# Two heads in adjacent words, an earlier layernorm and a key tile moved forward in a fused transformer block

## The chip, the cores and the metric

The kernel runs on 1 core of one Trainium2 chip. It is timed in device microseconds for one launch. A core has five engines with queues of their own: TensorE (PE, with its weight loads shown apart as PEld), VectorE (DVE), ScalarE (ACT), GpSimd (POOL) and SyncE (SP, which here only issues DMAs). They order their work among each other by semaphores alone.

## The reference

One block of a small transformer on 8 sequences of 256 tokens and width 192, 12 heads of 64. Token 0 has no place in the grid; tokens 1 to 255 stand in a grid of 17 rows by 15 columns.

```python
h = embed(x) * sqrt(192) + positions                      # (8, 256, 192)
y = layernorm(h)
q, k, v = split(y @ qkv_w.T)                              # 12 heads of 64
iv, ih = clip(dv, -14, 14) + 15, clip(dh, -14, 14) + 15   # 0 where either token is token 0
attn = softmax((q @ k.T + einsum(q, tab_kv[iv] + tab_kh[ih])) / 8)
out = attn @ v + einsum(attn, tab_vv[iv] + tab_vh[ih])
h = h + out @ proj_w.T + proj_b
h = h + gelu(layernorm(h) @ in_weight.T + in_bias) @ out_weight
```

## The kernel before, in words

A sequence is called a batch. Everything is fp32, split into a high part (rounded to the matmul's format) and a low part (the rest), so that a product is the sum of three matmuls: high by high, low by high, high by low.

**Order of the work.** The 8 batches run one after the other, each in 12 steps, one per head (`plan`, L44). A step of batch b holds b's own attention and, as fillers, side tiles of batch b+1 ("front": x, q, k, a, b, v) and of batch b-1 ("tail": c0, r1, c1, o); r0 is b's own. The order is written out by hand in `plan`, and every engine follows it in its own program. In each even step PE does the scores of two heads (a pair r), then in every step `turn_p` (transposes the probabilities of the head two steps back), `values` (three steps back), then the side tiles. Each side tile fills one of four PSUM banks in turn, so it waits until the tile four places earlier has been moved out.

**The front of a batch.** `normalise` (DVE, L810) writes the layernormed tokens into `hn`; the x tile transposes them on PE (L987, L989); ACT and DVE split the result into `x_hi` and `x_lo`. The q and k tiles multiply these with the weights (`project`, L992), each tile two pairs of heads with 256 columns each; ACT copies the bank to the high part (L573), DVE subtracts for the low part (L600 for q, L175 for k). In the k tiles a further matmul of two columns (L1001, `key_t0` by `at_0`) adds the relative term of token 0 to its key.

**Relative terms of the keys.** For the queries of one grid row (tiles a, 17 rows, 5 to a tile) or one grid column (tiles b, 15 columns, 5 to a tile) the table slice is the stationary operand (34 or 30 columns) and the queries of the 6 pairs are the moving one: `rel_keys` (L1053), three matmuls per row or column, of 15 x 6 = 90 or 17 x 6 = 102 columns. In SBUF `q_hi` and `q_lo` lie as [128, 6 pairs, 256 tokens], and `of_row` and `of_column` make the pair the innermost dimension, so neighbouring columns of the matmul lie 1 KB apart. ACT moves the results to `rel_stage`, SP's DMAs (L445) spread them into `rel_whole`, POOL splits that into `rel` (L501, L175), and `scores` (L1021) adds it by a fourth matmul. In `scores` q and rel are the stationary operands, [64, 128 queries], read contiguously; two heads of a pair run in the two halves of the array at once.

**Probabilities of head h.** DVE takes the maxima (L839), ACT the exponentials with their sums (L677), DVE inverts the sums (L844), POOL scales (L524), PE transposes (L1031), ACT and DVE split (L686, L175), PE multiplies with the values (L1044 to L1046), ACT moves the two parts out (L693, L695). At the start of a batch DVE runs `normalise` for the next batch before the maxima:

```python
for s, tl in enumerate(steps):
    if s == 0 and b.exists(1) and b.exists(-1):
        normalise(b.after(1), filled["x"], hn_ready)
    if s % 2 == 0:
        maxima(b, s)
        maxima(b, s + 1)
```

Ahead of batch 0 stand the loads, the embedding, the split of the weights and the front of batch 0 (`FIRST_FRONT`, another order of tiles); behind batch 7 the feed-forward part.

Of the kernel before, what the change touches and what calls it, by code (L numbers as in the profile page):

```python
# [43 lines left out]
def plan(with_tail, with_front):  # L44
# [15 lines left out]
    front(3, ("a", 0), ("a", 1), ("k", 0))  # L60
# [64 lines left out]
TURN, WEIGH = 2, 3  # L125

# [51 lines left out]
def build(nc, tok, etab, pe, qkw, proj_w, proj_b, key_a, key_b, val_rel, t0_in, key_hot, val_hot,  # L178
          ident_in, w1_in, b1_in, w2_in, out):
    with ExitStack() as ctx:  # L180
# [43 lines left out]
        with ExitStack() as early:  # L224
# [20 lines left out]
        q_hi[1] = sb("q_hi1", [128, PAIRS, S], F32R)  # L245
        q_lo[1] = sb("q_lo1", [128, PAIRS, S], F32R)
# [6 lines left out]
        rel_stage = sb("rel_stage", [128, PAIRS, S])  # L253
        a_stage, b_stage = rel_stage[0:AW], rel_stage[64:64 + BW]
        rel_whole = sb("rel_whole", [128, PAIRS, S])
        rel = sb("rel", [128, PAIRS, S], F32R)
        q_hi[0] = sb("q_hi0", [128, PAIRS, S], F32R)
        q_lo[0] = sb("q_lo0", [128, PAIRS, S], F32R)
# [1034 lines left out]
```

## Time and profile before

| | us |
|---|---|
| median of 3 runs | 578.39 |
| lowest and highest of them | 576.25, 582.48 |
| the profiled execution | 578.48 |
| its span, first to last instruction | 576.7 |
| mean granted share of TensorE's clock in it | 0.938 |
| PE busy in the span | 515.5 |
| DVE busy | 373.9 |
| ACT busy | 340.7 |
| POOL busy | 185.0 |

The profiled execution lies within 0.1 us of the median, and 1.8 us of it lie outside the span. Busy time of PE counts every matmul from its start to its modelled end; matmuls overlap, so how dense PE works is read from the distance between the starts of neighbouring matmuls.

### The profile page before, as it was taken

How to read it: one execution, taken by the hardware profiler on the slowest of the kernel's cores; microseconds unless marked ns; L12 is line 12 of the kernel's file. 1: busy time of each engine (PE TensorE's matmuls, PEld its weight loads, DVE VectorE, ACT ScalarE, POOL GpSimd, SP SyncE). 2: the span in 40 equal slices, each digit the busy share in tenths (PEclk: the TensorE clock that was granted, in tenths of full speed). 3: DMA queues.
4: the chain of work that ended last, by engine and by line, in shares of the span. 5: the costliest groups of instructions: out<-in, count | busy, mean ns of one | idle time of the engine just before them, and what ended most of it. 6: DMA issues, size and time to landing. Idle time of an engine off the chain costs nothing.

```text
span 576.7 us, 11915 instructions
## 1 busy us (share of the span) xinstructions
PE 515.5 (89%) x4496; PEld 490.4 (85%) x4496; DVE 373.9 (65%) x910; ACT 340.7 (59%) x926; POOL 185.0 (32%) x177
## 2 busy tenths in 40 slices
PE   4795998799989998999899989998999878889997
PEld 3794998699979997999789978997899768779996
DVE  5854447776777677767776776687668888752220
ACT  4354577477647764776467646764676676634331
POOL 4804424512451245123512351236123563100000
PEclk9889799799979997999799979997999899889999
DMA  8624021003000300030003000200021200000001
GB/s 219 102 29 123 2 35 22 2 2 50 7 2 2 50 8 2 2 48 8 2 2 44 13 2 1 43 15 1 1 37 21 96 2 1 1 1 28 24 19 41
DMA packets 14002, 15.98 MB, mean 28 GB/s; under 512 B 7421, under 2 KB 11716, under 8 KB 13732
## 3 DMA queue, kind: packets, MB, share of 16 engines
q1 hardware_dynamic: 13802, 15.17, 13.7%
q8 instruction: 36, 0.59, 0.4%
q14 instruction: 20, 0.16, 0.1%
q10 hardware_dynamic: 144, 0.07, 0.0%
HBM read 7.36 MB, written 2.36 MB: 17 GB/s over the span
## 4 chain that ended last, share of the span: by engine, by line
PE 64%; DVE 13%; ACT 10%; issue 6%; SPq 4%; POOL 2%; DMA 1%; DVEq 0%; POOLq 0%
PE bank L1002 20%; PE bank L1057 9%; PE bank L1021 7%; PE bank L1031 6%; PE bank L1130 6%; PE bank L1189 5%; ACT P L677 5%; DVE OT L643 4%; PE bank L1051 3%; PE bank L1044 2%; PE bank L1046 2%; PE bank L1045 2%; DVE hn L814 2%; SPq L420 2%; DVE negmax L839 1%
## 5 line engine op out<-in xcount | busy, mean ns | idle before, releaser
L524 POOL TENSOR_TENSOR P<-P,rden 128x512 f32<-128x512 f32 x96 | 98.9, 1042 | 272.6 <-DVE rden L844 272.5
L686 ACT ACTIVATE PT_hi<-bank 128x512 fp32r<-128x512 f32 x96 | 57.3, 597 | 79.5 <-PE bank L1031 79.1
L677 ACT ACTIVATE P<-bank,negmax 128x256 f32<-128x256 f32 x192 | 89.1, 471 | 20.4 <-DVE negmax L839 19.2
L643 DVE TENSOR_TENSOR OT<-bank,OT 64x225 f32<-64x225 f32 (+2 forms) x224 | 84.6, 378 | 5.0 <-PE bank L1051 0.4
L1031 PE MATMUL bank<-ident,P 128*128 128x128 f32 x384 | 65.0, 295 | 17.7 <-DVE PT_lo L175 15.2
L175 DVE TENSOR_TENSOR PT_lo<-bank,PT_hi 128x512 fp32r<-128x512 f32 x96 | 65.5, 682 | 20.9 <-ACT PT_hi L686 19.8
L839 DVE TENSOR_REDUCE negmax<-bank 128x2 f32<-128x512 f32 x96 | 61.6, 683 | 13.6 <-PE bank L1021 13.1
L1002 PE MATMUL bank<-x_hi,wa_hi 128*128 128x256 f32 x192 | 60.4, 325 | 8.7 <-DVE x_lo L175 5.3
L1031 PEld LDWEIGHTS bank<-ident,P 128*128 128x128 f32 x384 | 44.4, 148 | 27.7 <-issue 16.4
L1057 PE MATMUL bank<-q_hi,key_hi 128*34 128x90 f32 (+3 forms) x272 | 60.9, 249 | 5.3 <-DVE q_lo L600 5.3
L1044 PE MATMUL bank<-PT_hi,V_hi 128*128 128x256 f32 x192 | 64.1, 334 | 1.0 <-DVE WT L175 0.5
L1057 PE MATMUL bank<-q_lo,key_hi 128*34 128x90 f32 (+3 forms) x272 | 61.1, 250 | 0.0
L1057 PE MATMUL bank<-q_hi,key_lo 128*34 128x90 f32 (+3 forms) x272 | 60.7, 249 | 0.0
L1051 PE MATMUL bank<-WT,val_sb 96*64 96x90 f32 (+1 forms) x528 | 55.8, 256 | 0.4
L1046 PE MATMUL bank<-PT_lo,V_hi 128*128 128x256 f32 x192 | 56.1, 292 | 0.0
L1045 PE MATMUL bank<-PT_hi,V_lo 128*64 128x256 f32 x192 | 55.9, 291 | 0.0
L175 DVE TENSOR_TENSOR WT<-bank,WT 32x256 fp32r<-32x256 f32 x96 | 40.5, 422 | 22.6 <-ACT WT L693 21.1
L1002 PE MATMUL bank<-x_hi,wa_lo 128*128 128x256 f32 x192 | 54.9, 298 | 0.0
L1051 PEld LDWEIGHTS bank<-WT,val_sb 96*64 96x64 f32 x528 | 51.3, 151 | 1.4 <-DVE OT L643 0.9
L1002 PEld LDWEIGHTS bank<-x_hi,wa_hi 128*128 128x128 f32 x192 | 41.0, 214 | 10.2 <-issue 10.2
L1002 PE MATMUL bank<-x_lo,wa_hi 128*128 128x256 f32 x144 | 44.0, 306 | 0.0
L1044 PEld LDWEIGHTS bank<-PT_hi,V_hi 128*128 128x128 f32 x192 | 38.7, 202 | 3.7 <-ACT OT L695 0.9
(112 smaller groups left out, 1284.2 us busy)
## 6 DMA issues: line engine op xcount, KB each, us to landing
rel_whole<-rel_stage SPq DMA_DIRECT2D x32, 96.0 KB, 3.5
rel_whole<-rel_stage SPq DMA_DIRECT2D x32, 90.0 KB, 2.9
out<-OT SPq DMA_DIRECT2D x8, 192.0 KB, 2.0
raw_sb<-in_qkw SPq DMA_DIRECT2D x3, 384.0 KB, 7.9
raw_sb<-in_qkw SPq DMA_DIRECT2D x6, 192.0 KB, 7.9
val_raw<-in_val_rel SPq DMA_DIRECT2D x3, 264.0 KB, 5.8
pw_sb<-in_proj_w SPq DMA_DIRECT2D x1, 576.0 KB, 4.5
rel_whole<-in_w SPq DMA_DIRECT2D x1, 576.0 KB, 4.2
```

The costliest lines, as they stand in the source:

```text
L175: return eng.tensor_tensor(low, whole, high.bitcast(F32), ALU.subtract)
L524: pool.tensor_tensor(P[h % 3][:], P[h % 3][:], rden[:, h % 4, :].unsqueeze(2).to_broadcast([128, TC, S]), ALU.mult).then_inc(probs_scaled, 1)
L643: ins = eng.tensor_tensor(dst, src, dst, ALU.add)
L677: ins = act.activation(P[h % 3][:, t, :], score_bank[h % 2][:, t * S:t * S + S], ACT.Exp, bias=negmax[:, h % 4, t:t + 1], accum_out=den[:, ...
L839: dve.tensor_reduce(negmax[:, h % 4, :], score_bank[h % 2][:, :].rearrange("p (t s) -> p t s", t=TC), AX.X, ALU.max, negate=True).then_inc ...
L1002: ins = mm(out_t, *((x, wt) if x_stays else (wt, x)), start=(n == 0), stop=(n == len(terms) - 1))
L1031: ins = pe_.transpose(pt_bank[:, k * S + t * 128:k * S + t * 128 + 128], P[h % 3][:, t, k * 128:k * 128 + 128], ident[:])
L1044: mm(U, V_hi[p][:, k, h, :], PT_hi[h % 2][:, k, :], start=(k == 0), stop=False)
L1045: mm(U[0:DH], V_lo[p][:, k, h, :], PT_hi[h % 2][:, k, :], start=False, stop=False)
L1046: ins = mm(U, V_hi[p][:, k, h, :], PT_lo[h % 2][:, k, :], start=False, stop=(k == TC - 1))
L1051: return mm(out_t, val_sb[:, g * DH:g * DH + DH], sums, start=True, stop=True)
L1057: ins = mm(out_t, key[:, cols], queries(q[b.par]), start=(n == 0), stop=(n == len(terms) - 1))
```

## The change

Four things change. (1) `q_hi`, `q_lo`, `rel_stage`, `rel_whole` and `rel` become [128, 3 thirds, 256 tokens, 2]: pairs 2j and 2j+1 lie in adjacent words of each token. Everything that reads or writes them follows: the moving operand of a row is now 3 strips x 3 thirds x 10 adjacent words, that of a column 3 thirds x 17 tokens x 2 adjacent words; the outputs in PSUM lie in the same order; the moves of a q tile read PSUM with two words 1 KB apart side by side; the weights of `scores` are every second word. (2) `normalise` for batch b+2 runs on DVE at the end of step 6 of batch b, in place of that for b+1 at the start of batch b. (3) In step 3 the key tile k 0 goes ahead of a 0 and a 1. (4) The key term of token 0 is added by DVE while the k tile is moved out, so the two-column matmuls go and DVE gets two operations on [128, 2] more per k tile; ACT leaves token 0 out of its copy. The preparation ahead of batch 0 shrinks with it, SP issues two small DMAs more there, and PE waits for it at the first v tile in place of the first k tile.

```diff
-    front(3, ("a", 0), ("a", 1), ("k", 0))
+    front(3, ("k", 0), ("a", 0), ("a", 1))
...
+NORMALISE = 6
...
+def pair_row(t, g):
+    return t[:, :, 1:S].rearrange("p r (v a j) e -> p v a r (j e)", v=STRIPS, j=STRIP)[:, :, g]
+def pair_column(t, g):
+    return t[:, :, 1:S].rearrange("p r (v a j) e -> p v j r a e", v=STRIPS, j=STRIP)[:, g // STRIP, g % STRIP]
+def pair_row_sums(G, n):
+    return G[:, 0:n * RN].rearrange("p (r v a f) -> p r v a f", r=THIRDS, v=STRIPS, f=2 * STRIP)
+def pair_column_sums(G):
+    return G[:, 0:CPT * CN].rearrange("p (r a j e) -> p r a j e", r=THIRDS, j=STRIP, e=2)
...
+                sp.dma_start(key_t0_sb[r, :], key_t0).then_inc(ld_t0, 16)
...
+                if kind == "q":
+                    hi, lo, whole = q_hi[p][:, j], q_lo[p][:, j], G[:, :].rearrange("p (r s) -> p s r", r=2)
...
-                    ins = high_low(eng, lo[:, pairs, :], whole, hi[:, pairs, :])
+                    eng.tensor_scalar(hi[:, pairs, 0], whole[:, :, 0], key_t0s[:, 0:1], None, ALU.add).then_inc(t0_added, 1)
+                    high_low(eng, lo[:, pairs, 1:S], whole[:, :, 1:S], hi[:, pairs, 1:S])
+                    eng.wait_ge(t0_added, b.at(TILES["k"], j + 1))
+                    ins = eng.scalar_tensor_tensor(out=lo[:, pairs, 0], in0=whole[:, :, 0], scalar=key_t0s[:, 0:1],
+                                                   in1=hi[:, pairs, 0].bitcast(F32), op0=ALU.add, op1=ALU.subtract)
...
-                    if s == 0 and b.exists(1) and b.exists(-1):
-                        normalise(b.after(1), filled["x"], hn_ready)
...
+                    if s == NORMALISE and b.exists(2):
+                        normalise(b.after(2), filled["x"], hn_ready)
...
-                    terms = ((q_hi[p][:, r, queries], k_hi[:, r, :]), (q_lo[p][:, r, queries], k_hi[:, r, :]),
-                             (q_hi[p][:, r, queries], k_lo[:, r, :]), (rel[:, r, queries], key_hot_sb[:]))
+                    hi, lo, near = (t[:, r // 2, queries, r % 2] for t in (q_hi[p], q_lo[p], rel))
+                    terms = ((hi, k_hi[:, r, :]), (lo, k_hi[:, r, :]), (hi, k_lo[:, r, :]), (near, key_hot_sb[:]))
...
-                        more = [(G[:, r * S:r * S + 2], key_t0[:], at_0[:, 0:2])] if kind == "k" else ()
...
-                        ins = rel_keys(sums[:, :, STRIP * m:STRIP * m + STRIP, :], b, a_cols(g), lambda q: of_row(q, g))
+                        ins = rel_keys(sums[:, :, m], b, a_cols(g), lambda q: pair_row(q, g))
...
-                        ins = rel_keys(column_sums(G[0:BW])[:, m], b, b_cols(g), lambda q: of_column(q, g))
+                        ins = rel_keys(pair_column_sums(G[0:BW])[:, :, :, m], b, b_cols(g), lambda q: pair_column(q, g))
```

On DVE, at the boundary between batch 1 and batch 2, before (OT is the attention output that the tail adds to, hn the layernormed tokens):

```order
L643 TENSOR_TENSOR OT<-bank,OT 64x3x3x10
L646 TENSOR_TENSOR OT<-bank,OT 64x3
L814 TENSOR_SCALAR hn<-h_sb,mv,rstd 128x192 x2
L839 TENSOR_REDUCE negmax<-bank 128x2 x2
L175 TENSOR_TENSOR PT_lo<-bank,PT_hi 128x512
```

and now:

```order
L685 TENSOR_TENSOR OT<-bank,OT 64x3x3x10
L688 TENSOR_TENSOR OT<-bank,OT 64x3
L881 TENSOR_REDUCE negmax<-bank 128x2 x2
L206 TENSOR_TENSOR PT_lo<-bank,PT_hi 128x512
L206 TENSOR_TENSOR WT<-bank,WT 32x256
```

The maxima follow the last r0 tile directly. On DVE in steps 6 and 7, now (in step 7 the k tile is k 1):

```order
L881 TENSOR_REDUCE negmax<-bank 128x2 x2
L206 TENSOR_TENSOR PT_lo<-bank,PT_hi 128x512
L206 TENSOR_TENSOR WT<-bank,WT 32x256
L856 TENSOR_SCALAR hn<-h_sb,mv,rstd 128x192 x2
L886 RECIPROCAL rden<-den 128x2
L206 TENSOR_TENSOR PT_lo<-bank,PT_hi 128x512
L886 RECIPROCAL rden<-den 128x2
L206 TENSOR_TENSOR WT<-bank,WT 32x256
L685 TENSOR_TENSOR OT<-bank,OT 64x3x85 x2
L641 TENSOR_SCALAR k_hi<-bank,key_t0s 128x2
L206 TENSOR_TENSOR k_lo<-bank,k_hi 128x2x255
L644 SCALAR_TENSOR_TENSOR k_lo<-bank,key_t0s,k_hi 128x2
```

The two operations of `normalise` stand between WT and the first reciprocal, where nothing stood, and the k tile's one subtraction has become three operations. On PE, in step 3 behind tile r1 0 (whose last row is the first here), before:

```order
L1051 MATMUL bank<-WT,val_sb 64x3x30 x5
L1057 MATMUL bank<-q_hi,key_hi 34x3x30
L1057 MATMUL bank<-q_lo,key_hi 34x3x30
...
L1002 MATMUL bank<-x_hi,wa_hi 128x256
L1002 MATMUL bank<-x_lo,wa_hi 128x256
L1002 MATMUL bank<-x_hi,wa_lo 128x256
L1002 MATMUL bank<-x_hi,wb_hi 128x256
L1001 MATMUL bank<-at,key_t 128x2
L1002 MATMUL bank<-x_hi,wb_lo 128x256
```

and now:

```order
L1092 MATMUL bank<-WT,val_sb 64x3x30 x5
L1043 MATMUL bank<-x_hi,wa_hi 128x256
L1043 MATMUL bank<-x_lo,wa_hi 128x256
L1043 MATMUL bank<-x_hi,wa_lo 128x256
L1043 MATMUL bank<-x_hi,wb_hi 128x256
L1043 MATMUL bank<-x_hi,wb_lo 128x256
```

The ten matmuls of k 0, without the two-column ones, now stand ahead of the thirty of a 0 and a 1.

## Rows read from the trace of the kernel before

**Rows 1.** Who waited for whom: us in total, times, longest; whole span.

```profile
PE bank L987 <- DVE hn L814: 8.9, 7, 2.0
PE bank L1057 <- DVE q_lo L600: 5.3, 6, 0.9
PE bank L1002 <- DVE val_t L175: 3.4, 1, 3.4
```

**Rows 2.** Busy time by stretch: us, PE, PEld, DVE, ACT, POOL, clock, DMA.

```profile
219.20:222.10 2.90, 0.73 (x6) 0.42 (x5) 2.75 (x4) 1.28 (x5) 2.11 (x2) 1.00 0.00 0
222.10:225.40 3.30, 2.88 (x15) 2.71 (x15) 2.21 (x7) 3.17 (x11) 0.00 (x0) 0.50 0.01 2
239.50:248.10 8.60, 8.60 (x98) 8.16 (x97) 6.93 (x18) 6.49 (x20) 2.04 (x2) 1.00 0.01 3
248.10:256.60 8.50, 8.50 (x85) 8.12 (x83) 4.50 (x11) 6.41 (x17) 2.08 (x2) 1.00 0.35 51
470.80:473.70 2.90, 1.49 (x12) 1.39 (x13) 1.82 (x4) 2.83 (x11) 1.73 (x3) 1.00 0.00 0
```

**Rows 3.** Timeline of DVE (start us, us; in brackets idle before), batch 3's start.

```profile
218.35 0.15 DVE L646 TENSOR_TENSOR OT<-bank,OT 64x3 f32<-64x3 f32 x1
218.53 1.63 DVE L814 TENSOR_SCALAR hn<-h_sb,mv,rstd 128x192 f32<-128x192 f32 x2
220.08 1.27 DVE L839 TENSOR_REDUCE negmax<-bank 128x2 f32<-128x512 f32 x2
```

**Rows 4.** Timeline of PE, the q tiles behind batch 3's start.

```profile
225.43 0.55 PE L1002 MATMUL bank<-x_hi,wa_hi 128*128 128x256 f32 x1 [0.46 <-DVE x_lo L175]
...
228.56 0.41 PE L1002 MATMUL bank<-x_hi,wb_lo 128*128 128x256 f32 x1
```

**Rows 5.** Timeline of PE in batch 2, step 3: tiles a 0, a 1, k 0.

```profile
178.22 0.22 PE L1057 MATMUL bank<-q_hi,key_hi 128*34 128x90 f32 x1 [0.88 <-DVE q_lo L600]
...
179.99 0.24 PE L1057 MATMUL bank<-q_hi,key_lo 128*34 128x90 f32 x1
...
180.47 0.28 PE L1002 MATMUL bank<-x_hi,wb_hi 128*128 128x256 f32 x1
180.59 0.17 PE L1001 MATMUL bank<-at,key_t 128*128 128x2 f32 x1
180.62 0.36 PE L1002 MATMUL bank<-x_hi,wb_lo 128*128 128x256 f32 x1
180.82 0.28 PE L1002 MATMUL bank<-x_hi,wa_hi 128*128 128x256 f32 x1
```

**Rows 6.** Timeline of PE in batch 2, step 5: tile b 0.

```profile
188.73 0.28 PE L1057 MATMUL bank<-q_lo,key_hi 128*30 128x102 f32 x1
...
189.97 0.28 PE L1057 MATMUL bank<-q_hi,key_lo 128*30 128x102 f32 x1
```

**Rows 7.** Groups by line and shape: busy us, mean ns, idle before.

```profile
L1057 PE MATMUL bank<-q_hi,key_hi 128*30 128x102 f32 x120 | 33.2, 277 | 0.0
L1057 PE MATMUL bank<-q_hi,key_hi 128*34 128x90 f32 x136 | 26.0, 232 | 5.3 <-DVE q_lo L600 5.3
L1001 PE MATMUL bank<-at,key_t 128*128 128x2 f32 x48 | 8.2, 170 | 0.0
```

**Rows 8.** Timeline of ACT in batch 3, step 6.

```profile
251.89 0.38 ACT L695 ACTIVATE OT<-bank 64x256 f32<-64x256 f32 x1
```

**Rows 9.** Timeline of PE in batch 3, step 7: `values`.

```profile
252.42 0.36 PE L1044 MATMUL bank<-PT_hi,V_hi 128*128 128x256 f32 x1
```

**Rows 10.** Timeline of DVE in batch 3, steps 6 and 7.

```profile
252.35 0.17 DVE L844 RECIPROCAL rden<-den 128x2 f32<-128x2 f32 x1
254.58 0.69 DVE L175 TENSOR_TENSOR PT_lo<-bank,PT_hi 128x512 fp32r<-128x512 f32 x1 [2.06 <-ACT PT_hi L686]
```

**Rows 11.** Groups of ACT by line and shape: moves out of PSUM.

```profile
L573 ACT ACTIVATE q_hi<-bank 128x512 fp32r<-128x512 f32 x24 | 14.1, 597 | 22.4 <-PE bank L1002 22.4
L573 ACT ACTIVATE rel_stage<-bank 30x510 f32<-30x510 f32 x24 | 14.0, 587 | 6.3 <-PE bank L1057 5.9
```

More of the change, by code:

```diff
@@ L244, in build @@
         q_hi, q_lo = [None] * 2, [None] * 2
-        q_hi[1] = sb("q_hi1", [128, PAIRS, S], F32R)
-        q_lo[1] = sb("q_lo1", [128, PAIRS, S], F32R)
+        q_hi[1] = sb("q_hi1", [128, THIRDS, S, 2], F32R)
+        q_lo[1] = sb("q_lo1", [128, THIRDS, S, 2], F32R)
         WT = [sb(f"WT{f}", [3 * REL, HALF, S], F32R) for f in range(2)]
@@ L251, in build @@
         P = [sb(f"P{p}", [128, TC, S]) for p in range(3)]
-        rel_stage = sb("rel_stage", [128, PAIRS, S])
+        rel_stage = sb("rel_stage", [128, THIRDS, S, 2])
         a_stage, b_stage = rel_stage[0:AW], rel_stage[64:64 + BW]
[L255 to L258, printed above, removed]
+        rel_whole = sb("rel_whole", [128, THIRDS, S, 2])
+        rel = sb("rel", [128, THIRDS, S, 2], F32R)
+        q_hi[0] = sb("q_hi0", [128, THIRDS, S, 2], F32R)
+        q_lo[0] = sb("q_lo0", [128, THIRDS, S, 2], F32R)
         k_hi = sb("k_hi", [128, PAIRS, S], F32R)
@@ L312, in build @@
         t0_high = sem("t0_high")
+        t0_added = sem("t0_added")
         front_dma = sem("front_dma")
@@ L592, in evacuate @@
                 pairs = slice(2 * j, 2 * j + 2)
-                hi, lo = (q_hi[p], q_lo[p]) if kind == "q" else (k_hi, k_lo)
-                whole = G[:, :].rearrange("p (r s) -> p r s", r=2)
+                if kind == "q":
+                    hi, lo, whole = q_hi[p][:, j], q_lo[p][:, j], G[:, :].rearrange("p (r s) -> p s r", r=2)
+                else:
+                    hi, lo, whole = k_hi, k_lo, G[:, :].rearrange("p (r s) -> p r s", r=2)
                 if on_act:
-                    copy(hi[:, pairs, :], whole, SCALE if kind == "q" else 1.0).then_inc(moved_hi[kind], 1)
+                    if kind == "q":
+                        copy(hi, whole, SCALE).then_inc(moved_hi["q"], 1)
+                    else:
+                        copy(hi[:, pairs, 1:S], whole[:, :, 1:S]).then_inc(moved_hi["k"], 1)
                     return
@@ L599, in evacuate @@
                 if kind == "q":
-                    ins = eng.scalar_tensor_tensor(out=lo[:, pairs, :], in0=whole, scalar=SCALE,
-                                                   in1=hi[:, pairs, :].bitcast(F32), op0=ALU.mult, op1=ALU.subtract)
-                else:
-                    ins = high_low(eng, lo[:, pairs, :], whole, hi[:, pairs, :])
+                    ins = eng.scalar_tensor_tensor(out=lo, in0=whole, scalar=SCALE,
+                                                   in1=hi.bitcast(F32), op0=ALU.mult, op1=ALU.subtract)
+                else:
+                    eng.tensor_scalar(hi[:, pairs, 0], whole[:, :, 0], key_t0s[:, 0:1], None, ALU.add).then_inc(t0_added, 1)
[3 more added lines that the diff above has]
+                                                   in1=hi[:, pairs, 0].bitcast(F32), op0=ALU.add, op1=ALU.subtract)
             elif kind == "x":
@@ L778, in _ @@
             dve.memset(ones[:], 1.0).then_inc(low_set, 1)
-            for t in (key_t0, val_t0, at_0):
+            for t in (val_t0, at_0):
                 dve.memset(t[:].bitcast(F32), 0.0).then_inc(t0_cleared, 1)
@@ L1082, in fill @@
                         pe_.wait_ge(raw_lo, 2 if kind == "q" else 4)
[L1083 to L1084 removed]
                     for r in range(2):
                         n0 = (0 if kind == "q" else H * DH) + (2 * j + r) * 128
[L1087 to L1088 removed]
+                        ins = project(G[:, r * S:r * S + S], False, slice(0, S), w_qkv, slice(n0, n0 + 128))
                 elif kind == "v":
```

66 lines of the change are left out of this document (34 added, 32 removed).

## The prediction

> **What bounds the kernel now.** I read the list of waits first, then the busy times by stretch, then the timelines of one batch. The waits that end at PE are few and repeat: six batches wait about 0.9 us for the low part of q at a 0, six of the seven waits for `hn` belong to batches 1 to 6, and one wait of 3.4 us stands ahead of batch 0 [rows 1]. Between them PE does not pause: in steps 4 to 7 it is busy 8.60 of 8.60 and 8.50 of 8.50 us [rows 2]. So in most of a batch PE's own rate sets the time, and a matmul that starts the next one sooner is time saved, as long as no chain through the other engines ends at the same moment. At the start of a batch it is the reverse: PE is busy 0.73 of 2.90 us and waits for DVE and ACT, and in the stretch behind it the granted clock is 0.50, which is 1.2 GHz in place of 2.4 [rows 2].
>
> The rate is read from starts. A matmul of 256 contiguous columns starts the next one 0.12 us later (180.47 to 180.59), 0.47 ns per column. The 30 matmuls of a 0 and a 1 take 1.77 us in 29 distances, 0.061 us for 90 columns [rows 5]. Those of b 0 take 1.24 us in 13, 0.095 us for 102 columns, 0.93 ns each [rows 6]. So the columns that lie 1 KB apart cost up to twice what contiguous ones do.
>
> **The change part by part, for one of the six batches 1 to 6.**
>
> *Relative terms.* A batch has 51 row matmuls (17 rows by 3) and 45 column matmuls (15 by 3). At the contiguous rate they would take 0.042 and 0.048 us. The other end is a line through the two-column matmul, 0.03 us (180.59 to 180.62), and the 256-column one [rows 5]: 0.061 and 0.065, nothing gained on rows. I take 0.048 and 0.053, near the first end, since each word is now read beside its neighbour and 256 columns is the nearest row of plain reading. Gain: 51 x 0.013 = 0.66 us and 45 x 0.042 = 1.89 us. Not all of the second is on the path: in step 6 ACT moves OT out at 251.89 + 0.38 = 252.27 [rows 8], and PE needs that for `values`, at 252.42 [rows 9]. Of the 0.63 us that b 1 gives there, 0.15 are gained; ACT is late next. That leaves 0.66 and 1.41 us.
>
> These rows fit a rule of the Trainium skill, Advanced Engine Details and Errata, section Memory Cachelines: at least two accesses to one 16-byte line of SBUF are wanted to absorb the latency. By it the pairs of words would read at the full rate (0.042 and 0.048 us, some 0.4 us per batch more than I take), and so would the weights of `scores`.
>
> *Two-column matmuls.* From its start to that of the next tile half 0.23 us pass (180.59 to 180.82), against 0.12 without it [rows 5]: the weights of the matmul behind it are not loaded behind two columns. Six per batch, 48 in all [rows 7], at 0.11: 0.66 us. What they did costs DVE two operations per k tile; the nearest row is the reciprocal of 128x2, 0.17 us [rows 10], so 3 x 0.34 = 1.0 us per batch. Queued behind them are the maxima of the next pair (steps 3 and 7) and a reciprocal (step 10). DVE is idle 1.7 of 8.60 us and 4.0 of 8.50 in the stretches of steps 4 to 7 [rows 2], so I count nothing; without that cover it is 1.0 us per batch, 6 in all.
>
> *k 0 first.* The ten matmuls of k 0 (over 1.1 us) stand in the wait of 0.88 us for q_lo [rows 5]. k 0 needs x, long done, and a bank that q 1 left. Gain 0.88 us. ACT and DVE now move k 0 out ahead of a 0, whose copy nobody needs soon.
>
> *Normalise.* DVE goes from the last OT tile to the maxima at 218.53 in place of 220.08 [rows 3]. The whole start hangs on these maxima: exponentials, OT, exponentials, x_hi, x_lo, and at 225.43 the q tiles [rows 4]. Gain 1.55 us. At the end of step 6 the pair stands ahead of the reciprocal of head 6, and behind that DVE is idle for 2.06 us [rows 10]; even at its 1.63 us [rows 3] it fits. Behind the reciprocal wait POOL's scaling and a transpose two steps later. Cost: nothing.
>
> *The clock.* At half clock the 14 distances from 225.43 to 228.56 take 3.13 us [rows 4], at full clock 14 x 0.12 = 1.68. So 1.45 us more are gained where the clock no longer falls. It fell behind a stretch with PE busy 0.73 of 2.90 us; behind one with 1.49 of 2.90 it did not [rows 2]. The new start has x's transposes earlier and two shorter gaps, about 0.8 and 1.4 us in 4.1, which is nearer to the second. I count half: 0.7 us.
>
> *Layout elsewhere.* ACT read PSUM six words apart at no price (587 ns for 510 against 597 ns for 512 [rows 11]), so I count nothing for q's moves with words 1 KB apart; double time would be 0.6 us a tile, two tiles of it uncovered, 1.2 us per batch. The weights of `scores` at every second word: no row shows strided weights. Bounds: nothing, to a doubled load (the first rival). I take nothing, because 256 columns flow behind each load.
>
> Sum for a batch: 0.66 + 1.41 + 0.66 + 0.88 + 1.55 + 0.7 = 5.86 us, six times 35.2. **Batch 0** has no early gap of this kind and its even steps wait for ACT sooner: I take 2.2 us for its tiles (0.66 + 0.66 + 1.26, less 0.4 for a 2 and k 2, which lie in even steps). **Ahead of it** PE's 3.4 us wait ends, since k 0 no longer needs the token-0 terms; DVE still prepares them before it moves q out, and SP issues two DMAs more, so I take 2.5 (0 to 3.4). Batch 7 and the feed-forward part have none of it. 35.2 + 2.2 + 2.5 = 39.9 us off the profiled 578.5, which is the median: **539 us**. With the clock full everywhere 534, falling everywhere 543.
>
> **Rivals.**
> *Doubled weight loads.* The exposed load is worth 0.11 us [rows 5]. If strided weights took twice as long, each of the 8 steps of a pair's scores would grow by that: 48 x 0.11 = 5.3 us a batch, 42 in 8 batches: 581, within 1% of before. Against it: loads have their own place beside the moving columns. 7%.
>
> *The outputs in PSUM set the column matmul.* Before, it wrote 17 runs of six words, now 51 runs of two. If the excess of 0.042 us is a price per run (2.5 ns), it becomes 0.126: 0.179 us per matmul, 45 x 0.084 = 3.8 us a batch slower; rows with 9 runs of ten at 0.070, 0.5 slower. With 1.55, 0.88 and 0.66 gained that is +1.2 a batch, 7 in six, 3.6 more in batch 0, 2.5 off ahead of it: 587, **slower**. It decides from about 0.18 us per column matmul, where the other gains (3.75 us over 45) are spent. For it: rows write 30 words in one run and are cheaper than columns. Against it: they still cost 0.061. 7%.
>
> The Trainium skill, PSUM — Partial Sum Buffer, Specifications, says that any non-contiguous pattern in PSUM slows matmuls significantly, which is this rival; the rows so far fit the reading side as well.
>
> *The layout does not change the rate.* Then rows and columns stay at 0.061 and 0.095, something else holding them: (0.66 + 0.88 + 1.55) x 6 + 3.2 = 22 us: 557. 11%.
>
> *Another engine sets the pace.* ACT is busy 6.41 of 8.50 us in steps 6 and 7 [rows 2], where PE would need 7.0 (8.50 less 2 x 0.63 and 0.22). If all that PE saves on its tiles turns into waits for ACT and DVE, 2.43 x 6 + 2.5 = 17 us are left: 561. 9%.
>
> **How the numbers follow.** The forecast holds 64%, other cases 2%. Its own range is 529 (clock full, contiguous rates, the whole 3.4 us) to 550 (the price of q's moves on top of a falling clock). Taking in the third and fourth rival, the range is 529 to 562; the first two and the rest lie outside. A measurement here tells about 1% from no change. Faster by over 1%: forecast, third and fourth, 85%. Within 1%: the first, 7%. Slower: the second and part of the rest, 8%.
>
> **What would show it.** Starts of column matmuls about 0.053 us apart, of row matmuls 0.048; no two-column matmul; no wait of PE for q_lo at a 0 nor for `hn`; a batch some 5 to 6 us shorter; scores still 0.12 us apart. Clock: full or half behind the start of a batch. Wrong would be: scores 0.2 apart, column matmuls at 0.095 or more, or new waits of PE for ACT in steps 3 to 7 as large as what its tiles saved.

## Result and the profile after

The changed kernel takes **550.91 us** (median of four executions, 547.19 to 553.38) against 577.97 before, a ratio of **0.9515**, 95% interval 0.9435 to 0.9595. Its profiled span is 550.5 us against 576.7, the mean granted clock 0.965 against 0.938. The forecast was 539, its own range 529 to 550, and with the third and fourth rival taken in 529 to 562. Ratios go by the executions in the faster of the chip's two states, so they can differ a little from the ratio of the medians.

Who waits for whom in the changed kernel (us in total, times, longest), PE's rows that answer to [rows 1]:

```profile
PE bank L1072 <- DVE PT_lo L206: 14.5, 13, 2.1
PE bank L1043 <- DVE x_lo L206: 10.4, 8, 2.0
PE bank L1098 <- DVE k_lo L644: 3.2, 1, 3.2
PE bank L1043 <- DVE q_lo L638: 2.1, 1, 2.1
PE bank L1028 <- DVE hn L856: 2.0, 1, 2.0
```

The wait for `hn` is left once, ahead of the first batch, and the six waits for q_lo at a 0 are gone, as forecast. What stands at a batch's start now is PT_lo and then x_lo. The wait of 3.4 us ahead of batch 0 did not end, it moved: PE now waits there 2.1 and 0.8 us for q_lo and 3.2 us for k_lo.

Where a batch begins with the scores of its first pair, these are stretches of the changed kernel: all that lies ahead of batch 0, a piece of that, batch 0, batches 1, 2 and 3, and all that follows behind batch 6 (us, then busy time of PE, PEld, DVE, ACT, POOL, clock, DMA):

```profile
0.00:50.50 50.50, 32.45 (x246) 30.84 (x246) 32.61 (x92) 23.17 (x40) 20.83 (x20) 0.97 0.60 128
20.00:35.00 15.00, 8.87 (x92) 8.25 (x91) 14.70 (x45) 5.54 (x11) 7.15 (x6) 0.99 0.30 68
50.50:95.90 45.40, 39.38 (x372) 36.38 (x372) 25.44 (x61) 31.20 (x93) 19.29 (x19) 0.92 0.14 26
95.90:152.00 56.10, 53.05 (x497) 50.31 (x495) 42.72 (x108) 37.47 (x107) 21.04 (x21) 0.94 0.10 16
152.00:205.00 53.00, 50.72 (x497) 48.06 (x496) 41.82 (x105) 37.27 (x106) 20.14 (x20) 1.00 0.10 17
205.00:259.20 54.20, 51.92 (x496) 49.31 (x494) 41.75 (x105) 37.20 (x106) 20.03 (x20) 0.97 0.11 16
...
421.00:550.50 129.50, 112.60 (x871) 107.47 (x869) 66.06 (x181) 62.64 (x164) 23.23 (x25) 0.96 0.07 24
```

The same stretches of the kernel before, ahead of batch 0 with the same piece, batch 0, batch 3 and the end, with two pieces of batch 2 that an experiment needs below:

```profile
0.00:53.30 53.30, 37.16 (x250) 35.96 (x251) 32.17 (x88) 23.10 (x40) 20.93 (x20) 0.90 0.60 122
20.00:35.00 15.00, 11.56 (x60) 11.37 (x59) 12.83 (x37) 3.50 (x8) 7.14 (x6) 0.66 0.35 65
53.30:99.70 46.40, 41.03 (x378) 38.14 (x378) 24.03 (x53) 31.21 (x93) 19.61 (x19) 0.89 0.14 25
167.00:170.00 3.00, 2.54 (x13) 2.44 (x12) 2.41 (x8) 0.86 (x3) 2.41 (x3) 0.50 0.02 5
170.00:173.00 3.00, 3.00 (x29) 2.73 (x28) 1.29 (x2) 1.20 (x2) 0.60 (x1) 0.85 0.01 3
216.30:274.30 58.00, 54.38 (x503) 51.74 (x500) 41.79 (x98) 37.25 (x106) 20.10 (x20) 0.94 0.10 15
448.50:576.70 128.20, 111.33 (x870) 106.28 (x868) 65.80 (x180) 62.46 (x164) 22.88 (x25) 0.96 0.08 24
```

Batches 1 to 6 last 421.0 - 95.9 = 325.1 us against 448.5 - 99.7 = 348.8, which is 23.7 of the 26.2 us. Ahead of batch 0 come 2.8, in batch 0 1.0, and the end is 1.3 longer. A batch with the clock full is 53.0 us long (batches 2 and 6); 1, 3, 4 and 5 still have half clock behind their start and take 54.2 to 56.1. Batch 1 is 0.8 us longer than the others at full clock too (e11_warm below), so with the clock full the six would take 6 x 53.0 + 0.8 = 318.8, and half clock still costs about 6.3 us here.

PE's timeline in batch 2 (start us, us): two of the scores, the ends of a 0 with a 1, and of b 0, which answer to [rows 5, 6]:

```profile
152.26 0.29 PE L1062 MATMUL bank<-k_hi,q_lo 64*128 64x256 f32 x2
...
152.99 0.28 PE L1062 MATMUL bank<-key_hot_sb,rel 64*128 64x256 f32 x2
...
169.00 0.21 PE L1098 MATMUL bank<-q_hi,key_hi 128*34 128x90 f32 x1
...
170.49 0.22 PE L1098 MATMUL bank<-q_hi,key_lo 128*34 128x90 f32 x1
...
177.70 0.25 PE L1098 MATMUL bank<-q_hi,key_hi 128*30 128x102 f32 x1
...
179.00 0.27 PE L1098 MATMUL bank<-q_hi,key_lo 128*30 128x102 f32 x1
```

Row matmuls: 1.49 us in 29 distances, 0.051 us, where it was 0.061. Column matmuls: 1.30 us in 14 distances, 0.093 us, where it was 0.095; 0.053 was forecast. Scores: 0.73 us in six distances, 0.12 us, as before. Groups by line and shape (busy us, mean ns of one) say the same, beside [rows 7]; the two new small operations on DVE take 219 and 212 ns:

```profile
L1098 PE MATMUL bank<-q_lo,key_hi 128*30 128x102 f32 x120 | 32.8, 274 | 0.0
L1098 PE MATMUL bank<-q_lo,key_hi 128*34 128x90 f32 x136 | 23.0, 222 | 0.0
```

The largest term of the relative part did not come. Column matmuls at 0.093 us stand next to the 0.095 that the prediction named as a sign of being wrong. The theories at this point: **W**, the short runs that column matmuls write to PSUM hold them (the second rival's side); **R**, what they read from SBUF holds them, pairs too; **N**, neither does.

### The profile page after: what moved, and what is told of

It is laid out like the page before. It is cut to its first block, busy times and chain, and to the rows that moved or that the text cites. A ratio compares the mean times of both kernels' runs of the same rounds, so it can differ in the third digit from the quotient of the medians.

```text
span 550.5 us, 11867 instructions
## 1 busy us (share of the span) xinstructions
PE 495.1 (90%) x4448; PEld 469.5 (85%) x4448; DVE 375.2 (68%) x956; ACT 340.7 (62%) x926; POOL 184.8 (34%) x177
## 4 chain that ended last, share of the span: by engine, by line
PE 63%; DVE 17%; ACT 8%; issue 5%; SPq 4%; POOL 2%; DMA 1%; DVEq 0%; POOLq 0%
PE bank L1043 19%; PE bank L1098 9%; PE bank L1062 6%; PE bank L1169 6%; PE bank L1228 6%; PE bank L1072 6%; DVE OT L685 6%; ACT P L719 4%; PE bank L1092 3%; PE bank L1085 3%; PE bank L1086 2%; PE bank L1087 2%; DVE negmax L881 2%; DVE V_lo L206 2%; ACT WT L735 1%
## 5 line engine op out<-in xcount | busy, mean ns | idle before, releaser
L1072 PE MATMUL bank<-ident,P 128*128 128x128 f32 x384 | 62.4, 286 | 17.5 <-DVE PT_lo L206 14.5
L1072 PEld LDWEIGHTS bank<-ident,P 128*128 128x128 f32 x384 | 42.6, 144 | 27.3 <-issue 15.9
L1085 PE MATMUL bank<-PT_hi,V_hi 128*128 128x256 f32 x192 | 61.9, 322 | 1.0 <-DVE WT L206 0.6
L1098 PE MATMUL bank<-q_hi,key_hi 128*34 128x90 f32 (+3 forms) x272 | 57.3, 240 | 4.0 <-DVE k_lo L644 3.2
L1098 PE MATMUL bank<-q_lo,key_hi 128*34 128x90 f32 (+3 forms) x272 | 57.4, 242 | 0.0
L1098 PE MATMUL bank<-q_hi,key_lo 128*34 128x90 f32 (+3 forms) x272 | 57.3, 242 | 0.0
L1087 PE MATMUL bank<-PT_lo,V_hi 128*128 128x256 f32 x192 | 53.9, 281 | 0.0
L1086 PE MATMUL bank<-PT_hi,V_lo 128*64 128x256 f32 x192 | 53.8, 280 | 0.0
L1043 PEld LDWEIGHTS bank<-x_hi,wa_hi 128*128 128x128 f32 x192 | 39.4, 205 | 14.3 <-issue 11.9
L1085 PEld LDWEIGHTS bank<-PT_hi,V_hi 128*128 128x128 f32 x192 | 36.6, 191 | 5.1 <-ACT OT L737 2.0
```

The source lines that it names most:

```text
L1043: ins = mm(out_t, *((x, wt) if x_stays else (wt, x)), start=(n == 0), stop=(n == len(terms) - 1))
L1072: ins = pe_.transpose(pt_bank[:, k * S + t * 128:k * S + t * 128 + 128], P[h % 3][:, t, k * 128:k * 128 + 128], ident[:])
L1085: mm(U, V_hi[p][:, k, h, :], PT_hi[h % 2][:, k, :], start=(k == 0), stop=False)
L1086: mm(U[0:DH], V_lo[p][:, k, h, :], PT_hi[h % 2][:, k, :], start=False, stop=False)
L1087: ins = mm(U, V_hi[p][:, k, h, :], PT_lo[h % 2][:, k, :], start=False, stop=(k == TC - 1))
L1098: ins = mm(out_t, key[:, cols], queries(q[b.par]), start=(n == 0), stop=(n == len(terms) - 1))
```

## Experiments

Every ratio is against the kernel before on the same chip.

**Results of b side by side in PSUM** (e1_b_out).

```diff
-rearrange("p (r a j e) -> p r a j e", r=THIRDS, j=STRIP, e=2)
+rearrange("p (j r a e) -> p r a j e", r=THIRDS, j=STRIP, e=2)
```

> The changed kernel, in which only the place of the column matmuls' results in PSUM is another: the 102 words of one matmul stand side by side, and ACT reads them out strided instead. What the matmuls read is left as it is. Theory W (the short runs of two words written to PSUM hold the column matmuls at 0.093 us): the 15 matmuls of a b tile go from 1.38 us to some 0.75 us, 0.05 us each, and some 1.4 us a batch come off, which gives about 542 us, as ACT's strided reading costs no more. Theory R (what holds them is that they read only two neighbouring words, 1 KB apart, at a time): nothing moves, 551 us. Theory N (neither side of the layout sets the rate): nothing moves either.

552.18 us, ratio 0.9574 (0.9543 to 0.9605). By line and shape:

```profile
L1098 PE MATMUL bank<-q_lo,key_hi 128*30 128x102 f32 x120 | 32.9, 274 | 0.0
```

274 ns as in the changed kernel: writing 102 words in one run in place of 51 gives nothing. Theory W falls. That ACT now reads PSUM strided costs nothing either (its move of a b tile takes 584 ns in both, 587 in [rows 11]).

**Reading side by side** (e2_read).

```diff
-rel_keys(..., lambda q: pair_column(q, g))
+rel_keys(..., lambda q: q[:].rearrange("p r s e -> p (r s e)")[:, CN * g:CN * g + CN]
+         .rearrange("p (r a e) -> p r a e", r=THIRDS, e=2))
```

and the same for rows.

> The changed kernel, in which row and column matmuls read 90 and 102 words that lie side by side, so the relative terms are formed with the queries of other positions (that part of the computation is changed); where their results go in PSUM is as in the changed kernel. Theory R: column matmuls go from 0.093 to about 0.05 us and row matmuls from 0.052 to about 0.043, some 1.4 + 0.4 us a batch, about 540 us. Theory W: both stay where they are, 551 us. Theory N: both stay as well; it differs from W in the run with the results side by side.

541.2 us, ratio 0.9385 (0.9343 to 0.9428). Groups by line and shape, and batch 3:

```profile
L1098 PE MATMUL bank<-q_lo,key_hi 128*30 128x102 f32 x120 | 20.0, 216 | 0.0
L1098 PE MATMUL bank<-q_lo,key_hi 128*34 128x90 f32 x136 | 20.0, 208 | 0.0
199.60:251.20 51.60, 48.70 (x499) 45.92 (x497) 41.86 (x105) 37.35 (x106) 20.15 (x20) 1.00 0.11 17
```

274 ns become 216 and 222 become 208, with the results written as in the changed kernel, in runs of two. So it is the reading: theory R. At full clock a batch now takes 51.6 us; the forecast's sum, with the clock full, makes 58.0 - 6.6 = 51.4. So apart from this rate its sum for a batch held, within some tenths of a us. That the whole comes near 539 owes something to chance, since the terms outside these batches and half clock missed in both directions.

**Results of b and c side by side** (e3_bc_out): as e1_b_out, and

```diff
-rearrange("p (a j r) -> p j a r", j=STRIP, r=PAIRS)
+rearrange("p (j a r) -> p j a r", j=STRIP, r=PAIRS)
```

> As the run with the results of the b tiles side by side in PSUM, and the same for the c tiles (the column part of the values, 30 matmuls of 102 columns a batch that read and write with a stride), where DVE reads them strided. Theory W: b tiles as in that run, and c matmuls go from 0.096 to about 0.05 us too, 30 x 0.045 = 1.3 us a batch less on PE, of which perhaps half on the path: 536 to 542 us. Theory R and theory N: c matmuls stay at 0.096, 551 us. If DVE pays for strided reading, its additions of a c tile get longer than in the changed kernel and the gain is smaller.

552.19 us (547.89 to 556.25), ratio 0.9523 (0.9474 to 0.9571). The c matmuls keep 279 ns, DVE's additions 417. What they write is not their limit either; how they read WT was left as it is.

**How long must a run be?** (e9_runs)

```diff
+READS = {("a", 0): (90, 1, 16), ("a", 1): (45, 2, 16), ("a", 2): (15, 6, 16),
+         ("b", 0): (102, 1, 2), ("b", 1): (51, 2, 4), ("b", 2): (25, 4, 16)}   # runs, words, distance in words
```

> The changed kernel, in which each tile of row and column matmuls reads queries in a pattern of its own and writes its results side by side, so the relative terms are formed with the queries of other positions (that part of the computation is changed). a 0 reads 90 single words 64 bytes apart, a 1 45 pairs 64 bytes apart, a 2 15 runs of six 64 bytes apart; b 0 reads every second word (102), b 1 51 pairs, each in 16 bytes of its own, b 2 25 runs of four, 64 bytes apart. Theory R1 (a break between runs costs 0.9 ns): a 1 0.081, a 2 0.055, b 1 0.093, b 2 0.069 us a matmul; single words as in the kernel before, a 0 0.084 and b 0 0.095. Theory L (16 bytes are read at once, and two words of each absorb the price): a 0 0.084, all the others at the contiguous rate, a 1 and a 2 0.042, b 0, b 1 and b 2 0.047. Theory D (distance between runs sets the price): b 0 and b 1, which stay close, at 0.048, a 1, a 2 and b 2 dearer than that by some 0.02.

PE's timeline in batch 3, first and last matmul of a 0 with a 1 (30), of a 2, b 0, b 1 and b 2 (15 each):

```profile
224.50 0.24 PE L1116 MATMUL bank<-q_hi,key_hi 128*34 128x90 f32 x1
...
226.81 0.26 PE L1116 MATMUL bank<-q_hi,key_lo 128*34 128x90 f32 x1
...
229.99 0.23 PE L1116 MATMUL bank<-q_hi,key_hi 128*34 128x90 f32 x1
...
230.74 0.22 PE L1116 MATMUL bank<-q_hi,key_lo 128*34 128x90 f32 x1
...
234.06 0.26 PE L1116 MATMUL bank<-q_hi,key_hi 128*30 128x102 f32 x1
...
235.35 0.27 PE L1116 MATMUL bank<-q_hi,key_lo 128*30 128x102 f32 x1
...
237.92 0.25 PE L1116 MATMUL bank<-q_hi,key_hi 128*30 128x102 f32 x1
...
239.21 0.28 PE L1116 MATMUL bank<-q_hi,key_lo 128*30 128x102 f32 x1
...
241.13 0.23 PE L1116 MATMUL bank<-q_hi,key_hi 128*30 128x100 f32 x1
...
241.80 0.21 PE L1116 MATMUL bank<-q_hi,key_lo 128*30 128x100 f32 x1
```

The one execution took 557.66 us, in which slow and cheap patterns are mixed; the tiles tell more. Per word: single words and pairs 64 bytes apart 2.31 / 29 / 90 = 0.89 ns; every second word and pairs 16 bytes apart 1.29 / 14 / 102 = 0.90; runs of six 0.75 / 14 / 90 = 0.60; runs of four, 64 bytes apart, 0.67 / 14 / 100 = **0.48**, which is the contiguous rate. None of the three theories had this: a break costs nothing behind four words that fill 16 bytes (against R1, which wanted 0.069 a matmul and got 0.048), two words of 16 bytes gain nothing (against L), and neither does nearness (against D). What fits is: a word costs 0.47 ns where its 16 bytes are read whole and in order, and 0.9 otherwise, alone or in pairs. Runs of six are then (4 x 0.47 + 2 x 0.9) / 6 = 0.61, and the changed kernel's row matmuls, runs of ten, 90 x (8 x 0.47 + 2 x 0.9) / 10 / 1000 = 0.050 us, measured 0.051. The row matmuls of the kernel before (single words 1 KB apart at 0.061 us, 0.68 ns each) do not fit; why they were cheaper than its columns stays open. Whether four words that straddle two groups of 16 bytes would do was not tried.

The Trainium skill, Advanced Engine Details and Errata, section Memory Cachelines, asks for at least two accesses to one 16-byte line to absorb the latency. For words that a matmul streams in, this trace disagrees: pairs, each in 16 bytes of its own, took 0.092 us for 102, and so did every second word; four took the full rate.

**Six words side by side** (e8_six).

```diff
-q_hi[1] = sb("q_hi1", [128, THIRDS, S, 2], F32R)
+q_hi[1] = sb("q_hi1", [128, S, PAIRS], F32R)
```

and likewise for q_lo, rel, rel_whole, rel_stage and what reads and writes them.

> The changed kernel with all six words of a token (three pairs of heads by two) side by side in q_hi, q_lo, rel_stage, rel_whole and rel, in place of two. A column matmul then reads 17 runs of six words, a row matmul 3 runs of 30; the weights of scores are every sixth word. Theory R1 (each break between runs costs the reading about 0.9 ns: 51 breaks were worth 0.093 less 0.048 us): column matmuls 0.048 + 17 x 0.0009 = 0.063 us, row matmuls 0.042 + 3 x 0.0009 = 0.045, so 45 x 0.030 + 51 x 0.007 = 1.7 us a batch less on PE, of which 1.4 on the path: about 541 us. Theory R2 (short runs cost the double whatever their length up to some bound not yet seen): column matmuls stay at 0.093, row matmuls fall to 0.045: 548 us. Against both stands the first rival of the prediction, weights read with a stride: if every sixth word makes the weight loads longer than the 256 columns ahead of them, scores go from 0.12 to 0.2 us apart, 48 x 0.08 = 3.8 us a batch, and this kernel is slower than the changed one, 575 us.

577.81 us, ratio 1.0007 (0.9990 to 1.0023); of ten executions one took 1492.86 us, for no known reason, and does not count in the ratio. PE's timeline in batch 2, two of the scores and the ends of a tile of column matmuls:

```profile
156.15 0.39 PE L1063 MATMUL bank<-k_hi,q_lo 64*128 64x256 f32 x2
...
157.51 0.39 PE L1063 MATMUL bank<-key_hot_sb,rel 64*128 64x256 f32 x2
...
184.79 0.22 PE L1099 MATMUL bank<-q_hi,key_hi 128*30 128x102 f32 x1
...
185.64 0.23 PE L1099 MATMUL bank<-q_hi,key_lo 128*30 128x102 f32 x1
```

Both things happened at once. Column matmuls fell to 0.85 / 14 = 0.061 us, where the reading of e9_runs gives 102 x 0.61 / 1000 = 0.062 for runs of six. But the scores' steps went from 0.12 to 1.36 / 6 = 0.227 us, 48 x 0.105 = 5.0 us a batch, and that took all of it and what the rest of the change had gained. The weight loads show why, here of this kernel, of the changed one and of the kernel before:

```profile
L1063 PEld LDWEIGHTS bank<-k_hi,q_lo 64*128 64x128 f32 x192 | 31.0, 319 | 0.0
```

```profile
L1062 PEld LDWEIGHTS bank<-k_hi,q_lo 64*128 64x128 f32 x192 | 19.4, 198 | 0.0
```

```profile
L1021 PEld LDWEIGHTS bank<-k_hi,q_lo 64*128 64x128 f32 x192 | 18.7, 191 | 0.0
```

Weights at every sixth word take 319 ns, at every second 198, side by side 191. This is the prediction's first rival, with its price, at a wider distance: what saved the change is that two words are close enough, not that loads have a place of their own.

**Without the pairs** (e4_no_layout): the kernel before with the other three parts.

```diff
-front(3, ("a", 0), ("a", 1), ("k", 0))
+front(3, ("k", 0), ("a", 0), ("a", 1))
 ...
+if s == 6 and b.exists(2): normalise(b.after(2), filled["x"], hn_ready)
 ...
-more = [(G[:, r * S:r * S + 2], key_t0[:], at_0[:, 0:2])] if kind == "k" else ()
```

> The kernel before with three of the four parts of the change (rows normalised two batches ahead, k 0 first, token 0 by DVE) and without the storing of heads in pairs. What the pairs are worth is then the distance to the changed kernel. By the trace of the changed kernel the pairs give only what the row tiles gained, about 0.4 us a batch: 554 us. By the prediction, whose column term was 1.41 us a batch, it would be 2.1 us a batch and about 15 us in all: 565 us. If the pairs cost something elsewhere (strided weights, short runs in PSUM), this kernel is faster than the changed one: below 549 us.

553.91 us, ratio 0.9595 (0.9562 to 0.9629), whose interval overlaps the changed kernel's. Batch 3:

```profile
206.10:259.30 53.20, 50.87 (x497) 48.43 (x494) 41.77 (x105) 37.28 (x106) 20.07 (x20) 1.00 0.11 16
```

53.2 us at full clock, 0.2 more than the changed kernel's 53.0. At full clock the pairs are worth 0.2 us a batch, where 2.1 were forecast. In the six batches together even that is lost: they last 420.4 - 96.4 = 324.0 us here and 325.1 in the changed kernel, as the clock is full in four of them here and in two there.

**Normalising alone** (e5_norm).

```diff
-if s == 0 and b.exists(1) and b.exists(-1): normalise(b.after(1), filled["x"], hn_ready)
+if s == 6 and b.exists(2): normalise(b.after(2), filled["x"], hn_ready)
```

> The kernel before with only the rows normalised two batches ahead. The prediction puts this at 1.55 us in each of six batches, 9.3 us, and half of 1.45 us a batch for the clock, 4.4: about 565 us against 578. If normalising in step 6 delays the reciprocal of head 6 or the value tile behind it, PE waits there for DVE and the gain is below 9 us. If the maxima were not what the start of a batch hangs on, the gain is near nothing, 577 us.

561.18 us, ratio 0.9716 (0.9683 to 0.9749), 16.6 us off where 13.7 were expected. Batch 3:

```profile
209.90:264.70 54.80, 51.64 (x505) 48.96 (x503) 40.91 (x98) 37.27 (x106) 20.13 (x20) 1.00 0.11 16
```

58.0 us become 54.8, with the clock full in all six batches. These 3.2 us are near the 1.55 for the normalising and the whole 1.45 for the clock, not half of it; how they divide between the two was not measured. This is the largest part of the change.

**k 0 first, alone** (e6_kfirst).

```diff
-front(3, ("a", 0), ("a", 1), ("k", 0))
+front(3, ("k", 0), ("a", 0), ("a", 1))
```

> The kernel before with only k 0 ahead of a 0 and a 1. The prediction puts this at the wait for q_lo, 0.88 us in six batches, 5.3 us: about 573 us against 578. If a k tile ahead of a 0 waits for its bank or for the token-0 terms, or if the two-column matmuls in it make it wait, the gain is smaller: 577 us.

Four executions took 579.80, 568.97, 877.60 and 578.23 us, too far apart for a ratio. In the profiled one (579.80) PE waits for q_lo nowhere in the six batches, and yet a batch lasts 57.9 to 58.2 us (batch 1 58.9), as before. The same two pieces of its batch 2, which begins at 158.1 (before: 158.5):

```profile
167.00:170.00 3.00, 2.80 (x13) 2.83 (x14) 2.04 (x7) 0.79 (x3) 2.79 (x3) 0.50 0.03 5
170.00:173.00 3.00, 3.00 (x21) 2.78 (x22) 1.15 (x2) 0.91 (x2) 0.21 (x1) 0.50 0.01 3
```

In the kernel before half clock ends early in the second piece (0.85, 29 matmuls). Here it lies on all of that piece, in which PE is busy 3.00 of 3.00 and starts 21; from 164 to 167 the clock is 0.88 here and 0.51 before, so half clock begins later. The wait is gone and half clock has moved onto work. That this took the whole 0.88 us is read from one execution; the 568.97 shows that it need not.

**Normalising and k 0 first** (e12_norm_k): both edits above.

> The kernel before with the rows normalised two batches ahead and k 0 ahead of a 0, without token 0 by DVE and without the pairs. With k 0 alone nothing came off, though the wait for q_lo was gone; normalising alone left every batch at full clock, 54.8 us long. Theory C (the half clock behind a batch's start took back what k 0 gave, since the slow stretch then lay over busy time of PE): with the clock full k 0 gives its 0.88 us, a batch of 53.9 us, 556 us. Rival: k 0 ahead of a 0 costs somewhere else what it gives, whatever the clock: a batch of 54.8 us, 561 us.

559.71 us, ratio 0.9700 (0.9655 to 0.9744), no gain to be told from e5_norm's. Batches 2, 3 and 4:

```profile
154.60:208.30 53.70, 51.43 (x503) 48.88 (x501) 41.06 (x98) 37.31 (x106) 20.11 (x20) 1.00 0.11 16
208.30:263.60 55.30, 53.03 (x503) 50.52 (x500) 41.06 (x98) 37.24 (x106) 20.06 (x20) 0.97 0.10 16
263.60:320.10 56.50, 54.26 (x505) 51.63 (x503) 41.16 (x98) 37.35 (x106) 20.14 (x20) 0.94 0.10 15
```

At full clock k 0 gives 54.8 - 53.7 = 1.1 us; in two batches half clock is back and takes 1.6 and 2.8. So the first reading of theory C, that k 0 pays once the clock is full, holds for the batch and not for the kernel.

**Filling PE's waits** (e11_warm).

```diff
+if s == 1 and b.k > 0:
+    warm(6, bank_free(*tl[0][3:5]))      # 6 matmuls of 256 columns, ahead of turn_p
 ...
+warm(8, G)                               # 8, ahead of the wait for x of q 0
```

> The changed kernel with matmuls that nobody needs in PE's two waits at the start of a batch: 6 of 256 columns ahead of the turning of P in step 1 (wait of 0.91 us) and 8 ahead of the first q tile (wait of 1.23 us), into a bank that the next tile overwrites; the outputs are those of the changed kernel. Theory C (the half clock behind these two waits takes 1.4 us in four of the six batches and 3.1 in batch 1): it stays full, and 4 x 1.4 + 1.7 = about 7 us come off, 544 us. Its rival: the clock falls for another reason than PE's idle time and nothing comes off, or the added matmuls delay the chain: 551 to 556 us.

546.87 us, ratio 0.9461 (0.9426 to 0.9496). Batch 1, batch 3 and the end:

```profile
96.00:149.70 53.70, 52.42 (x513) 49.82 (x510) 42.59 (x108) 37.42 (x106) 21.02 (x21) 1.00 0.11 16
...
202.60:255.50 52.90, 52.39 (x512) 49.82 (x510) 41.80 (x105) 37.22 (x106) 20.10 (x20) 1.00 0.11 16
...
414.10:546.00 131.90, 115.72 (x876) 110.99 (x874) 65.96 (x181) 62.38 (x164) 23.14 (x25) 0.94 0.07 23
```

The clock is full in all six batches; they last 414.1 - 96.0 = 318.1 us, 7.0 less. That is the price of half clock behind PE's two waits, shown by itself: only work that nobody needs was added. For the whole kernel the gain over 550.91 is not clear of noise, as the two intervals overlap. Behind batch 6 half clock is longer (0.94) and 2.4 us go back.

**x_hi early** (e10_x_early): ACT moves x out ahead of the second exponentials of step 0.

```diff
+if s == 0 and s >= b.ahead: side(tl)
 if s % 2 == 0: exps(b, s + 1)
-if s >= b.ahead: side(tl)
+if s > 0 and s >= b.ahead: side(tl)
```

> The changed kernel, in which ACT moves x_hi out ahead of the second exponentials of step 0 in place of behind them. In the changed kernel PE waits 1.23 us for x_lo at the start of each batch, and the two exponentials with their sums stand 0.92 us long ahead of the moves. Theory G (the gap at the start is the chain through ACT and DVE): the wait falls to about 0.3 us, 0.9 us in six batches, 5.5 us; with less idle time the clock stays full in more than two of six batches, up to 1.4 us for each of the other four: 540 to 545 us. Its rival: the transposes of head 0 and of head 1 then wait for their exponentials in steps 2 and 3, and the gain turns into those waits: 551 us.

544.60 us, ratio 0.9423 (0.9376 to 0.9470). Batch 2:

```profile
148.90:201.00 52.10, 50.67 (x497) 48.05 (x494) 41.86 (x105) 37.29 (x106) 20.10 (x20) 1.00 0.10 17
```

52.1 us against 53.0: the 0.9 us came, and the clock falls in batches 1 and 6 alone (0.97 in both). PE's total wait for PT_lo rises by 1.1 us, no more.

**Both** (e13_x_warm).

```diff
+warm(14 if b.k == 1 else 2, G)          # ahead of q 0
+warm(20, score_bank[1])                 # batch 0, behind a 1
+if b.k > 0 and s == 1 or b.k == B - 1 and s % 2 == 1:
+    warm(6, bank_free(*tl[0][3:5]))
```

> The changed kernel with both: ACT moves x_hi out ahead of the second exponentials, and PE's waits are filled with matmuls that nobody needs, 6 in step 1, 2 ahead of the first q tile (14 in batch 1, where the wait is 1.97 us), 6 in each odd step of the last batch, and 20 behind a 1 of the first batch, where PE waits 3.17 us for k_lo; the outputs are those of the changed kernel. From the run with x_hi early, 544.6 us: with the clock full in batches 1 and 6 as well, 1.8 + 1.6 us come off, ahead of batch 0 and in it 2 to 4, behind batch 6 up to 2: 537 to 541 us. Against it: the stretches of half clock come at other places in the same number, and the time stays at 544 us; or an added matmul stands ahead of work that was ready, and it is longer.

**541.69 us**, ratio 0.9380 (0.9355 to 0.9405), whose interval lies below that of the changed kernel. Batch 3:

```profile
200.80:252.90 52.10, 51.73 (x507) 49.13 (x504) 41.95 (x105) 37.27 (x106) 20.19 (x20) 1.00 0.11 17
```

All six batches are at full clock, batch 1 52.8 us long and the others 52.0 to 52.1. Ahead of batch 0 nothing came of it (51.4 us against 50.5), so the time is just above the 537 to 541 that were expected.

## Why the prediction was right and wrong

The direction held, and so did the range with the third and fourth rival taken in; the time lies just above the forecast's own range, 12 us above its centre, and one term is most of it. By the steps, for a batch with the clock full:

| step | forecast, us | measured, us | from |
|---|---|---|---|
| row matmuls | 0.66 | 0.49 by distances | 51 x (0.0610 - 0.0514) |
| **column matmuls** | **1.41** | **0.1 by distances** | 45 x (0.095 - 0.093) |
| both, in the length of the batch | 2.07 | 0.2 | 53.2 (e4_no_layout) to 53.0 |
| two-column matmuls | 0.66 | 0.5 | 53.7 (e12_norm_k) to 53.2 (e4_no_layout) |
| k 0 first | 0.88 | 1.1 | 54.8 (e5_norm) to 53.7 |
| normalise and clock | 1.55 + 0.7 (1.45 if always full) | 3.2, alone | 58.0 to 54.8 |

- **The step that failed is "I take 0.048 and 0.053, near the first end, since each word is now read beside its neighbour".** For the columns a neighbour was not enough: they stayed at 0.093 us, as pairs are read at the price of single words, and four words that fill 16 bytes at the contiguous one (e9_runs). The nearest row of plain reading was 256 words in one run, 128 times as long as the run of two that it was to stand for. The other end, nothing gained, was named for the rows (0.061) and the case for it stood as the third rival; for the columns it was what came.
- **Rows** came to 0.051 us, near the 0.048 that was taken, and the same rule gives 0.050. But this did not reach the length of a batch. Between a batch of e4_no_layout and one of the changed kernel, both at full clock, the distances between starts add up to 0.48 us less on the rows and 0.10 less on the columns, and to 0.16 more on the scores and 0.19 more on the turning of P. So the strided weights of the scores, put at nothing, seem to cost 0.16 us a batch (their loads take 198 ns in place of 191).
- Both together are short by 1.87 us, 11.2 in six batches.
- **The clock**, counted at half, was full in two batches of six and cost 6.3 us in the others, where 6 x 0.75 = 4.5 were allowed: 1.8 us. By itself the moved normalising had it full everywhere; with further parts that shortened PE's work half clock came back in some batches (e12_norm_k, e4_no_layout, the changed kernel).
- **k 0 first, two-column matmuls, normalise**: mechanism and size held at full clock, 0.26 us a batch above the forecast together, 1.6 in six. That DVE's two small operations cost nothing there fits too: in batch 2 PE waits for x_lo (1.2 us) and PT_lo (0.9) alone.
- **Ahead of batch 0** 2.8 us came for 2.5, and that is luck. PE's wait of 3.4 us was to end, and waits of 2.1, 0.8 and 3.2 us came in its place. DVE's preparation of the terms of token 0 did not get shorter in time: its first q_lo starts at 25.1 us where it was 24.3, and from 20 to 35 us DVE is busy 14.70 of 15.00. What PE gained lies in the clock of that piece, 0.99 in place of 0.66, which the prediction did not count.
- **Batch 0** gave 1.0 for 2.2. Without the pairs it takes 46.3 us (e4_no_layout), so the two-column matmuls gave 0.1 there, and the pairs 0.9 together with a clock of 0.92 in place of 0.89. **The end**, counted at nothing, is 1.3 us longer, all of it busy time of PE (112.6 in place of 111.3; idle 16.9 in both). Why is not known.
- The misses add up to 11.2 + 1.8 - 1.6 + 1.2 + 1.3 - 0.3 = 13.6, against 39.9 - 26.2 = 13.7.
- **The rivals.** Outputs in PSUM: not so (e1_b_out, e2_read). Doubled weight loads: not at every second word, but at every sixth with nearly the price named (e8_six). Another engine sets the pace: in e2_read, where column matmuls do run fast, a batch takes 51.6 us and PE's waits for ACT's OT add up to 3.3 us in the whole span (0.4 in the changed kernel), so it would not have.

Where the second rival is concerned, the Trainium skill, PSUM — Partial Sum Buffer, Specifications, says that non-contiguous patterns in PSUM slow matmuls significantly. No run here shows it: 51 runs of two words and one run of 102 took 274 ns alike, and with the reading side by side, runs of two were written at 216. Single words apart were not tried.

Open are the 0.061 us of the rows before, whether the c matmuls are held by how they read WT, why the turning of P takes 0.19 us more, and what of the extra 1.3 us at the end is due to the change.

## What to carry to other kernels

When a strided operand is to be made cheaper, price it by a row with the same length of run, or measure the run first: in float32, four words that fill 16 bytes ran at full rate, two did not. An operand has more than one reader, and the layout that serves the one that streams it can lengthen the weight loads of the one that holds it (from 191 to 319 ns here). Where the clock falls behind a gap at a fixed place of a loop, close or fill the gap before you shorten the work behind it, and price every other saving at the clock that will then be granted.

## What the runs showed of the hardware

- Words streamed into a matmul at full clock: 0.47 to 0.49 ns each in whole groups of 16 bytes, also where these lie 64 bytes apart; 0.89 to 0.93 alone or in pairs at the distances tried (8 bytes to 1 KB), but for the rows before (0.68).
- Weight loads of 128 words: 191 ns side by side in the kernel before, 198 at every second word, 319 at every sixth. So the two readers of SBUF differ: every second word costs the weights 7 ns in 191, and the streamed words nearly double (0.90 ns in place of 0.47).
- Matmuls whose results nobody reads, 14 a batch, made six batches 7.0 us shorter (325.1 to 318.1): PE is busy 1.7 us more in a batch, and half clock, which followed these waits in four of the six, is gone.
